# Graph attention with residual and layer norm: x loaded ahead of the adjacency, and one more key block of the mix in split fp32r

**Profile.** The page is one execution under the profiler, slowest core; times in us unless marked ns, Lnnn a source line. Parts: engine busy times, 40 slices in busy tenths (PEclk is TensorE's granted clock), DMA queues, the critical chain, the costliest instruction groups (busy, mean ns, idle before and its releaser), DMA issues.

```text
span 278.5 us, 5491 instructions
## 1 busy us (share of the span) xinstructions
PE 258.7 (93%) x1533; PEld 204.0 (73%) x1533; DVE 230.7 (83%) x606; ACT 213.8 (77%) x384; POOL 178.5 (64%) x258
## 2 busy tenths in 40 slices
PE   7968998999899997999999998999989999999990
PEld 6747776888677885778678786778758877778780
DVE  1889877897989888898888969798888978997565
ACT  3487978887897977888778977979678888877610
POOL 1368661826819777496938879297866969292563
PEclk9998999999999999999999999999999999999997
DMA  5999455044665555646754556844555458010113
GB/s 151 328 364 351 165 201 179 2 154 155 221 206 184 170 158 172 211 151 191 226 169 104 170 169 216 264 151 156 182 163 183 155 184 258 8 41 0 38 30 87
DMA packets 34422, 46.41 MB, mean 167 GB/s; under 512 B 1632, under 2 KB 26208, under 8 KB 34400
## 3 DMA queue, kind: packets, MB, share of 16 engines
q1 hardware_dynamic: 34400, 46.14, 51.0%
HBM read 41.95 MB, written 4.19 MB: 166 GB/s over the span
## 4 chain that ended last, share of the span: by engine, by line
PE 59%; DMA 14%; DVE 11%; ACT 7%; issue 6%; SPq 1%; DVEq 0%; ACTq 0%
DMA x_turn<-in_x_dram 14%; PE turned L533 13%; PE mix L556 12%; PE S L509 11%; PE S L517 6%; PE mix L561 4%; PE mix L560 3%; PE mix L559 3%; DVE masked L803 3%; DVE masked L792 3%; PE aux L481 2%; ACT probs L702 2%; PE aux L592 2%; ACT probsT_hi L712 1%; ACT u_hi L683 1%
## 5 line engine op out<-in xcount | busy, mean ns | idle before, releaser
L356 POOL TENSOR_SCALAR adj_sb<-adj_sb 128x1024 f32<-128x1024 int32 x64 | 73.9, 1155 | 17.9 <-DMA adj_sb<-in_adj_dram 13.0
L533 PE MATMUL turned<-ident,probs 128*128 128x128 f32 x512 | 77.7, 275 | 2.4 <-ACT probsT L712 1.2
L533 PEld LDWEIGHTS turned<-ident,probs 128*128 128x128 f32 x512 | 61.9, 141 | 20.1 <-issue 9.0
L702 ACT ACTIVATE probs<-masked,negmax 128x1024 f32<-128x1024 f32 x64 | 74.1, 1157 | 3.0 <-DVE negmax L803 2.6
L694 ACT COPY leaky<-S 128x1024 f32<-128x1024 f32 (+3 forms) x64 | 41.2, 643 | 27.8 <-PE S L517 20.3
L864 DVE TENSOR_TENSOR probsT_lo<-turned,probsT_hi 128x512 fp32r<-128x512 f32 x64 | 44.0, 687 | 21.4 <-ACT probsT_hi L712 21.0
L556 PE MATMUL mix<-probsT,x_sb 128*128 128x512 f32 x120 | 58.9, 593 | 0.0
L780 DVE SCALAR_TENSOR_TENSOR leaky<-S,leaky 128x1024 f32<-128x1024 f32 (+3 forms) x64 | 47.2, 737 | 11.3 <-ACT leaky L694 11.3
L803 DVE CUSTOM_DVE_ANT_0 masked<-leaky,adj_sb,oldmin 128x896 f32<-128x896 f32 (+6 forms) x56 | 48.9, 874 | 1.3
L712 ACT CAST probsT_hi<-turned 128x512 fp32r<-128x512 f32 x64 | 38.3, 599 | 11.0 <-PE turned L533 10.8
L364 POOL TENSOR_TENSOR u_lo<-u_sb,u_hi 128x512 fp32r<-128x512 f32 x14 | 18.0, 1287 | 43.3 <-ACT u_sb L689 43.2
(11 more groups left out here) (72 smaller groups left out, 374.7 us busy)
## 6 DMA issues: line engine op xcount, KB each, us to landing
adj_sb<-in_adj_dram SPq DMA_DIRECT2D x32, 1024.0 KB, 5.1
x_sb<-in_x_dram SPq DMA_DIRECT2D x8, 512.0 KB, 6.6
out_dram<-normed SPq DMA_DIRECT2D x15, 256.0 KB, 5.3
x_turn<-in_x_dram SPq DMA_DIRECT2D x7, 512.0 KB, 5.9
x_turn<-in_x_dram SPq DMA_DIRECT2D x2, 256.0 KB, 3.2
out_dram<-normed SPq DMA_DIRECT2D x2, 128.0 KB, 2.2
a_sb<-in_L_gnn_a_dram SPq DMA_DIRECT2D x4, 0.5 KB, 7.3
```

The source lines that it names most:

```text
L356: nc.gpsimd.tensor_scalar(mask[:, t % RA], adj_sb[:, t % RA], -1.0, BIG, ALU.add, ALU.mult) \
L533: mm = nc.tensor.transpose(turned[:, half, k * P:(k + 1) * P], probs[:, t % 2, j * P:(j + 1) * P], ident[:])
L702: nc.scalar.activation(probs[:, t % 2], masked[:, t % 2], ACT.Exp, bias=negmax[:, c:c + 1], scale=-1.0, accum_out=rowsum[:, c:c + 1]).then ...
```

**Old kernel.**

| What | Value |
|---|---|
| Time, median of 3 runs (lowest to highest) | 281.38 us (279.69 to 282.42) |
| Profiled execution: its own time / span | 280.32 us / 278.5 us |
| TensorE busy | 258.7 us, 93% |
| TensorE weight loads (they overlap the products) | 204.0 us, 73% |
| VectorE busy | 230.7 us, 83% |
| ScalarE busy | 213.8 us, 77% |
| GpSimd busy | 178.5 us, 64% |
| DMA, mean over the span | 167 GB/s |
| Mean granted TensorE clock, share of full speed | 0.989 |
| GpSimd mask (L356), 128x1024, each | 1155 ns |

**Task.**

```python
# x: (8, 1024, 128) f32; adj: (8, 1024, 1024) int32, 0 or 1 in the data; a_0..a_3: (128, 1)
def edge_scores(h, a_k):
    return leaky_relu(einsum('bid,bjd->bij', h * a_k[:, 0], h), 0.2)
scores = where(adj == 1, edge_scores(x, a_0), -9e15)
scores = where(adj == 2, edge_scores(x, a_1), scores)   # likewise 3 with a_2, 4 with a_3
alpha  = softmax(scores, axis=-1)
out    = layernorm(x + einsum('bij,bjd->bid', alpha, x))   # eps 1e-5, no affine
```

**Modification.** Two things change. The load of the next batch's x into x_turn is issued in step 4 of a batch, ahead of that step's adjacency load, and no longer in step 6 behind that step's adjacency load; it still waits until TensorE has read the buffer in step 5. Key block 3 of the mix, called LATE, is split by GpSimd into a high and a low fp32r part (two new operations on 128x512 for each of the first 15 groups), is moved to the last place of the mix, and is multiplied in three fp32r products in place of one fp32 product; for that the split of x takes five blocks where it took four. The last group's mix still takes block 3 in fp32. The counts of the `stored` semaphores begin at 16.

```diff
@@ -69,7 +69,8 @@
     LAST_G = NG - 1
     PAIR = 2 * P
 
-    MIX_ORDER = (0, 1, 4, 5, 2, 6, 3, 7)
+    LATE = G - 1
+    MIX_ORDER = (0, 1, 4, 5, 2, 6, 7, LATE)
     OLD = TB - 1
     RA = 8
 
@@ -90,8 +91,10 @@
         probsT = sb("probsT", [P, 2, G, HALF])
         probsT_hi = sb("probsT_hi", [P, 2, G, HALF], F32R)
         probsT_lo = sb("probsT_lo", [P, 2, G, HALF], F32R)
-        x_hi = sb("x_hi", [P, 2, TB - G, D], F32R)
-        x_lo = sb("x_lo", [P, 2, TB - G, D], F32R)
+        late_hi = sb("late_hi", [P, HALF], F32R)
+        late_lo = sb("late_lo", [P, HALF], F32R)
+        x_hi = sb("x_hi", [P, 2, TB - LATE, D], F32R)
+        x_lo = sb("x_lo", [P, 2, TB - LATE, D], F32R)
         h_hi = sb("h_hi", [P, 2, N], F32R)
         h_lo = sb("h_lo", [P, 2, N], F32R)
         u_hi = sb("u_hi", [P, 2, N], F32R)
@@ -164,6 +167,8 @@
         last_mixed = sem("last_mixed")
         last_mixT_ready = sem("last_mixT_ready")
         last_back_ready = sem("last_back_ready")
+        late_hi_ready = sem("late_hi_ready")
+        late_lo_ready = sem("late_lo_ready")
         rinv_ready = sem("rinv_ready")
         y_ready = sem("y_ready")
         stats_ready = sem("stats_ready")
@@ -267,6 +272,8 @@
 
         @block.sync
         def _(sp):
+            for slot in range(2):
+                sp.sem_inc(stored[slot], 16)
             sp.dma_start(a_sb[:, 0:1], a_0).then_inc(a_loaded, 16)
             for half in range(2):
                 sp.dma_start(x_turn[:, half * G:(half + 1) * G], x_b[0][:, half * G:(half + 1) * G]) \
@@ -289,6 +296,12 @@
                     sp.wait_ge(y_ready, due(r, PERIOD, TB * (n - 1)))
                     own_turn(sp, r, sp_turn)
                     sp.dma_start(x_sb[:, n % 2], x_b[index(r, BATCHES, n)]).then_inc(x_loaded[n % 2], 16)
+                n = s // TB + 2
+                if s % TB == G and n < B:
+
+                    sp.wait_ge(xT_ready, due(r, 2 * BATCHES, 2 * n))
+                    own_turn(sp, r, sp_turn)
+                    sp.dma_start(x_turn[:], x_b[index(r, BATCHES, n)]).then_inc(x_turn_loaded, 16)
                 if s % 2 == 0 and s + RA < T:
 
                     sp.wait_ge(masked_ready, due(r, PERIOD, s + 2))
@@ -296,12 +309,6 @@
                     q = (s + RA) // 2
                     sp.dma_start(adj_sb[:, s % RA:s % RA + 2, :], adj_p[index(r, PERIOD // 2, q)]) \
                         .then_inc(adj_loaded[q % (RA // 2)], 16)
-                n = s // TB + 2
-                if s % TB == TB - 2 and n < B:
-
-                    sp.wait_ge(xT_ready, due(r, 2 * BATCHES, 2 * n))
-                    own_turn(sp, r, sp_turn)
-                    sp.dma_start(x_turn[:], x_b[index(r, BATCHES, n)]).then_inc(x_turn_loaded, 16)
                 g, at = divmod(s - STORE, G)
                 if at == 0 and 0 <= g < LAST_G - 1:
 
@@ -318,7 +325,7 @@
                 sp.wait_ge(normed_ready, LAST_G + 1 + pair)
                 sp.dma_start(out_g[LAST_G][:, k], normed[:, LAST_G % 2, k]).then_inc(last_stored, 16)
             for slot in range(2):
-                sp.wait_ge(stored[slot], 16 * (LAST_G // 2))
+                sp.wait_ge(stored[slot], 16 * (LAST_G // 2) + 16)
             sp.wait_ge(last_stored, 16 * 3)
 
             def load_x(b):
@@ -364,6 +371,19 @@
                 nc.gpsimd.tensor_tensor(u_lo[:, n % 2, cols], u_sb[:], u_hi[:, n % 2, cols].bitcast(F32),
                                         ALU.subtract).then_inc(u_lo_ready, 1)
 
+            def split_late(r, g):
+
+                whole = probsT[:, g % 2, LATE]
+                pool.wait_ge(probsT_ready, due(r, PERIOD, G * (g + 1)))
+                if g >= 1:
+
+                    pool.wait_ge(mix_step, due(r, PERIOD, G * g))
+                own_turn(pool, r, pool_turn)
+                nc.gpsimd.tensor_scalar(late_hi[:], whole, 1.0, 0.0, ALU.mult, ALU.add).then_inc(late_hi_ready, 1)
+                pool.wait_ge(late_hi_ready, due(r, GROUPS, g + 1))
+                nc.gpsimd.tensor_tensor(late_lo[:], whole, late_hi[:].bitcast(F32), ALU.subtract) \
+                    .then_inc(late_lo_ready, 1)
+
             def split_x(r, n):
 
                 b = n % 2
@@ -372,9 +392,9 @@
 
                     pool.wait_ge(mix_step, due(r, PERIOD, TB * (n - 1)))
                 own_turn(pool, r, pool_turn)
-                nc.gpsimd.tensor_scalar(x_hi[:, b], x_sb[:, b, G:], 1.0, 0.0, ALU.mult, ALU.add).then_inc(x_hi_ready, 1)
+                nc.gpsimd.tensor_scalar(x_hi[:, b], x_sb[:, b, LATE:], 1.0, 0.0, ALU.mult, ALU.add).then_inc(x_hi_ready, 1)
                 pool.wait_ge(x_hi_ready, due(r, BATCHES, n + 1))
-                nc.gpsimd.tensor_tensor(x_lo[:, b], x_sb[:, b, G:], x_hi[:, b].bitcast(F32), ALU.subtract) \
+                nc.gpsimd.tensor_tensor(x_lo[:, b], x_sb[:, b, LATE:], x_hi[:, b].bitcast(F32), ALU.subtract) \
                     .then_inc(x_lo_ready, 1)
 
             def find_rstd(r, g, nth, k):
@@ -412,9 +432,8 @@
                 b = g % 2
                 find_rstd(r, g, g, slice(0, G))
                 pool.wait_ge(norm_step, due(r, 3 * GROUPS, 3 * g + 3))
-                if g >= 2:
-
-                    pool.wait_ge(stored[b], due(r, 8 * GROUPS, 16 * (g // 2)))
+
+                pool.wait_ge(stored[b], due(r, 8 * GROUPS, 16 * (g // 2) + 16))
                 own_turn(pool, r, pool_turn)
                 for k in range(G):
                     ins = nc.gpsimd.tensor_scalar(normed[:, b, k], y[:, b, k], negmean[:, b, k:k + 1],
@@ -431,6 +450,9 @@
                     split_low_u(r, n, half)
                 if s < T and s % TB == 4:
                     split_x(r, s // TB)
+                g, at = divmod(s - MIX, G)
+                if at == 0 and 0 <= g < LAST_G:
+                    split_late(r, g)
                 if (s - NORM) % G == 0 and s >= NORM and (s - NORM) // G < LAST_G - 1:
                     norm(r, (s - NORM) // G)
                 if s % TB == CHECK and TB <= s - CHECK <= T:
@@ -545,7 +567,11 @@
                 if j == G:
                     pe.wait_ge(probsT_lo_ready, due(r, PERIOD, G * (g + 1)))
                     pe.wait_ge(x_lo_ready, due(r, BATCHES, g // 2 + 1))
-                mm = mix_into(mix[:], g, j, slice(0, HALF), last=(i == TB - 1))
+                if j == LATE:
+                    pe.wait_ge(late_lo_ready, due(r, GROUPS, g + 1))
+                    mm = mix_parts(mix[:], g // 2 % 2, j, late_hi[:], late_lo[:], last=True)
+                else:
+                    mm = mix_into(mix[:], g, j, slice(0, HALF))
                 if i % 2:
                     mm.then_inc(mix_step, 1)
 
@@ -554,8 +580,11 @@
                 b = g // 2 % 2
                 if j < G:
                     return nc.tensor.matmul(to, x_sb[:, b, j], probsT[:, g % 2, j, rows], start=(j == 0), stop=False)
-                hi, lo = probsT_hi[:, g % 2, j - G, rows], probsT_lo[:, g % 2, j - G, rows]
-                x_high, x_low = x_hi[:, b, j - G], x_lo[:, b, j - G]
+                return mix_parts(to, b, j, probsT_hi[:, g % 2, j - G, rows], probsT_lo[:, g % 2, j - G, rows], last)
+
+            def mix_parts(to, b, j, hi, lo, last):
+
+                x_high, x_low = x_hi[:, b, j - LATE], x_lo[:, b, j - LATE]
                 nc.tensor.matmul(to, x_low, hi, start=False, stop=False)
                 nc.tensor.matmul(to, x_high, lo, start=False, stop=False)
                 return nc.tensor.matmul(to, x_high, hi, start=False, stop=last)
@@ -919,7 +948,7 @@
                 dve.wait_ge(norm_step, 3 * nth + 3)
 
                 slot = g % 2
-                dve.wait_ge(stored[slot], 16 * (g // 2))
+                dve.wait_ge(stored[slot], 16 * (g // 2) + 16)
                 for k in tiles:
                     ins = nc.vector.tensor_scalar(normed[:, slot, k], y[:, g % 2, k], negmean[:, g % 2, k:k + 1],
                                                   rstd[:, g % 2, k:k + 1], ALU.add, ALU.mult)
```

**Outcome.** The edit saved 3.5% of the run time.

| | before | after |
|---|---|---|
| Time, median of 4 runs (lowest to highest) | 281.0 us (279.69 to 282.42) | 271.27 us (270.52 to 271.58) |
| Ratio to before, 95% interval | | 0.9649 (0.9597 to 0.9701) |
| Profiled execution: its own time / span | 280.32 / 278.5 us | 271.32 / 269.5 us |
| TensorE busy | 258.7 us | 256.2 us |
| VectorE / ScalarE busy | 230.7 / 213.8 us | 234.0 / 212.5 us |

A forecast was written before the change was run, and what follows sets the result against it. TensorE was taken to bound the steady part; 7.2 us of waiting for x plus 2.6 us from the products made 9.8 us at most, about 7.5 expected, giving 274.0 us, range 270.8 to 279.5 us.

The forecast's parts named there:

- sum of at most 9.8 us: On TensorE: 7.2 us of waiting for the next x plus 2.6 us from the fp32r products, the most to be gained.
- some 2.3 us: Part of the 9.8 us not expected as gain, about 7.5 us being expected: VectorE has little slack near the batch boundary.
- TensorE sets the pace, and the wait for x goes: Steady part: TensorE, busy for 93% of the span, bounds it; x issued some 8 us earlier, against 1.4 us missing, ends the wait.
- The wait is worth 7.2 us: TensorE's wait for the next batch's x: 7.2 us over six batches, at most 1.4 us each, counted as gain.
- VectorE takes back about 2 us: Near the batch boundary: VectorE, busy for 231 us, has little slack; some of TensorE's wait becomes waits for its results.
- Three fp32r products for one fp32 product save 0.17 us a group, 2.6 us in all, directly on TensorE: Key block 3 of the mix: 0.69 us replaces 0.86 us in each of 15 groups, 2.6 us in all.
- GpSimd's added work meets idle time, so little of it reaches TensorE: Ahead of the split of u: about 28 us of added GpSimd work falls where it idles 43.3 us in 14 waits.
- its way to a slower kernel: Late split delays u's split and next scores 2 us in seven batches, VectorE slows: about 285.5 us; slower by over 1%: 0.05.

**Why the total was right, and which steps were wrong.**

The main cause of the 9.7 us is the x load: moved ahead of the adjacency, with the late split left out, the kernel took 271.40 us, against 281.4 us before on the same chip. The whole change took 271.27 us, against 281.0 us. The forecast was 274.0 us (270.8 to 279.5), from a sum of at most 9.8 us less some 2.3 us. The time held near the lower end of the range; that 9.7 us came so near the sum of 9.8 us is luck, as two of its terms were off in opposite ways and the 2.3 us weren't lost.

- **TensorE sets the pace, and the wait for x goes.** Right. TensorE's wait of 7.2 us for the next x is absent from the waits after. The forecast gave the earlier step, some 8 us sooner, as the reason. It isn't needed: with x issued behind the same masked tile as before, but ahead of the adjacency, the kernel took 271.18 us, and the transfer 3.8 us instead of 5.9. In the kernel before, an adjacency load issued at 100.79 us landed 4.9 us later, and the x load issued behind it at 101.50 us landed 1.9 us after that; this and the two times fit a queue that starts its transfers in the order of issue. The Trainium skill, "DMA: Bandwidth & Descriptors", section "Two DMAs through the same engine are not ordered", says that descriptors within one queue of an engine start in order, with which this agrees.
- **The wait is worth 7.2 us.** Too small. With the load moved alone every batch became 1.41 us shorter (32.25 to 30.83 us), of which the wait as listed is 1.2 us. The rest fits a slower restart behind a wait: the four transposes that had waited took 0.66 us in the chain, those that follow other products 0.44 us. Over the six waits that makes 8.5 us, and in the profiled executions 8.2 us from the step-5 transposes of the first load to the end. The 10.0 us by the medians (281.4 to 271.4 us) hold more than that; the rest isn't traced to the load.
- **VectorE takes back about 2 us.** Wrong. With the x load moved alone TensorE's waits list none for VectorE between 31 and 240 us, where the batch boundaries lie; the 1.7 us for the low part of the probabilities and the 0.5 us for the leaky scores (1.2 us each before) fall in the first 31 us. VectorE's idle time before splitting probabilities fell from 21.4 to 17.0 us, and nothing more came of it. Its busy share did not say whether TensorE would have to wait for it.
- **Three fp32r products for one fp32 product save 0.17 us a group, 2.6 us in all, directly on TensorE.** Right as the price of the products: 0.69 against 0.86 us in the chain. With the late split moved behind the split of u, a batch, two groups, takes 30.43 us against 30.83 us with the x load alone, and the profiled execution is 2.5 us shorter from the first late product on (225.8 against 228.3 us). But the kernel with the whole change is no quicker than with the x load alone beyond the runs' scatter (271.27 and 271.14 us against 271.40 us); in the traces it keeps about 1.0 us (227.4 and 227.2 us against 228.3 us).
- **GpSimd's added work meets idle time, so little of it reaches TensorE.** This is the step that failed. The work itself was larger than estimated, 34.3 us against 28 us. With the split made but its result not used, the kernel took 273.07 us, 1.7 us more than with the x load alone, and TensorE stood idle 0.93 us at one batch boundary until the split of u was done. The 43.3 us of idle time ahead of the split of u were slack for that split, which the next batch's scores wait for; the late split and a mask stood ahead of it in GpSimd's order. In the changed kernel the split of u ends 0.19 us before TensorE begins those scores, behind a gap, and two periods of five are half a microsecond long (30.91 and 30.92 us against 30.43). With the late split moved behind the split of u the kernel took 268.84 us, against 271.14 us beside it on the same chip; the traces show 1.4 to 1.6 us of these 2.3 us behind the first late split. The forecast had priced this path, as its way to a slower kernel, at 2 us for each of seven batches; what came in the changed kernel was a loss of at most half a microsecond in a batch. VectorE did run slower beside the busier GpSimd, as that way also said, but between 31 and 240 us the changed kernel's TensorE has no wait for it either.

So the traces show 9.2 us of the 9.7 us measured (252.0 to 242.8 us from the step-5 transposes of the first load to the end): some 8.2 us from x, where 7.2 had been counted, and about 1.0 us from the late split, where 2.6 had been counted. How much of the late split's cost behind the last batch boundary is the late u, and how much slower masking, stays open.

**What to carry to other kernels.**

A wait on a load that is short at the end of each period costs the wait and the slower restart behind it; look first at what stands ahead of that load in its queue, as its place among larger transfers that nobody needs soon can be enough. Idle time ahead of an instruction on a helper engine is not free room: ask what waits for that instruction, and put new work behind it. When two changes go in together, time each alone, even if the sum fits the forecast.

**What the runs showed of the hardware.**

VectorE's masking of new columns, whose two tensors both lie in SBUF (L803 before, L832 after), became slower beside the busier GpSimd, from 874 ns to 941 ns; the masking of old columns, which takes one of its tensors from PSUM (L821 after), stayed at 679 ns. Before:

```profile
L803 DVE CUSTOM_DVE_ANT_0 masked<-leaky,adj_sb,oldmin 128x896 f32<-128x896 f32 (+6 forms) x56 | 48.9, 874 | 1.3
```

and after:

```profile
L832 DVE CUSTOM_DVE_ANT_0 masked<-leaky,adj_sb,oldmin 128x896 f32<-128x896 f32 (+6 forms) x56 | 52.7, 941 | 1.3
L821 DVE CUSTOM_DVE_ANT_0 masked<-S,adj_sb 128x128 f32<-128x128 f32 (+6 forms) x56 | 38.0, 679 | 0.0
```

With the late split alone, the x load left where it was, the first of these took 978 ns. GpSimd's total doesn't decide it: with the late split one step later GpSimd was busy for 209.2 us, not much less than the 213.4 us of the changed kernel, and the same masking took 864 ns. What runs beside it fits better. In the changed kernel one masking began together with GpSimd's subtraction for the late split, which ran from 93.06 us for 1.28 us (start us, us, line, what):

```profile
93.07 1.54 DVE L832 CUSTOM_DVE_ANT_0 masked<-leaky,adj_sb,oldmin 128x256 f32<-128x256 f32 x1
```

With the late split moved behind the split of u, the masking of the same tile ran mostly beside GpSimd's masks, which lasted to 91.70 us, and took 0.61 us:

```profile
91.35 0.61 DVE L832 CUSTOM_DVE_ANT_0 masked<-leaky,adj_sb,oldmin 128x256 f32<-128x256 f32 x1
```

Of the 64 maskings of new columns ten in the changed kernel ran mostly beside that subtraction, and two in the other; the ten took 0.53 us longer in the mean than the shortest of their size.

The Trainium skill, "GPSIMD Engine Reference", section "Key points", says that GpSimd shares its SBUF interfaces with VectorE, with contention for VectorE's instructions with two SBUF inputs; the lines agree with it, one kind with such inputs slowed and one without them not.
